# Causal attention with a binarized feed-forward: value matmuls in four column tiles, shared denominators, half-height masks, eight probability tiles

## The edit

A value step becomes one event for two steps: four numerator matmuls of 32 stationary columns for each step, each in a column tile of its own, then denominator matmuls with 32 columns of ones (outside the first block, those of both steps in four column tiles; in the first block, two tiles, one step after the other). Each gets a PSUM bank. The causal mask is added by matmuls of 64 rows and 64 columns, in the same array mode as the scores. There are eight probability tiles in place of four. Numerators leave PSUM in one VectorE operation; the denominators in two copies or a copy and two additions. V is stored without the columns of ones, the rows of Wo are permuted, and the planner's costs and choices are changed, so the order of events is new.

```diff
-NPT = 4
+NPT = 8
-EARLY = 450.0
-QD = 25
-SLACK = {"B": 1200, "N": 500}
-V0 = 10
-VS = 7
+EARLY = 354.0
+MASK = 60.0
+B_SCORE, B_STAY, B_MANY, B_ONE, B_FILL = 349.0, 56.0, 193.0, -143.0, 222.0
+QD = 34
+SLACK = {"B": 1574, "N": 1129}
+V0 = 4
+VS = 8
...
-                need.append((("num", g), 0))
+                need += [(("num", g), 0), (("dsum", g), 2 * MM)]
...
+    def bias(self, kind, mode):
+        cost = SWITCH if mode != self.mode else 0.0
+        if kind == "scores":
+            return cost - B_SCORE
+        if kind == "pv":
...
+            if self.mode == 32:
+                return cost - B_STAY
+            return cost - (B_MANY if ready >= 2 or self.n_score - self.n_pv >= NPT else B_ONE)
+        return cost - (B_FILL if mode == self.mode else 0.0)
...
# pe_prog, scores
-                for n in (ev[1], ev[1] + 1):
-                    if banded:
-                        for eh in range(2):
-                            o = (n % 2) * 1024 + eh * 512 + (STEPS[n][2] - 4 * Ts) * 128
-                            mm = e.matmul(psS[:, o:o + 128], ident, maskt, start=False, stop=True)
-                        mm.then_inc(SEM["score"], 1)
+                    for q in range(2 if banded else 0):
+                        for eh in range(2):
+                            r = slice(64 * eh, 64 * eh + 64)
+                            o = (n % 2) * 1024 + eh * 512 + c0 + 64 * q
+                            mm = e.matmul(psS[:, o:o + 64], maskt[r, 128 * q:128 * q + 128],
+                                          maskt[r, 256:320], start=False, stop=(q == 1))
+                    mm.then_inc(SEM["score"], 1)
# pe_prog, pv
-                if k == 0 and g > 0:
-                    e.wait_ge(SEM["num_ev"], 4 * g)
-                vt = v_tile(P // 4 % 2, k)[:, (P % 4) * 192:(P % 4) * 192 + 192]
-                for eh in range(2):
-                    mm = e.matmul(psP[:, eh * 512 + c0:(eh + 1) * 512],
-                                  vt[:, eh * 64:eh * 64 + 128],
-                                  pt[n % NPT][:, eh * 512 + c0:(eh + 1) * 512],
-                                  start=(k == 0), stop=(k == 4 * Ts + 3))
-                mm.then_inc(SEM["pv"], 1)
+                if k0 == 0 and g > 0:
+                    e.wait_ge(SEM["num_ev"], g)
+                for n in (n0, n0 + 1):
...
+                    for q in range(4):
+                        eh, c = q % 2, 64 * (q % 2) + 32 * (q // 2)
+                        mm = e.matmul(psN[32 * q:32 * q + 32, c0:512], vt[:, c:c + 32],
+                                      pt[n % NPT][:, eh * 512 + c0:(eh + 1) * 512],
+                                      start=(k == 0), stop=(k == 4 * Ts + 3))
+                if k0 == 0 and g > 0:
+                    e.wait_ge(SEM["den_ev"], 3 * g)
+                for n in (n0, n0 + 1):
...
+                    for eh in range(2):
+                        q = eh if Ts == 0 else 2 * (n % 2) + eh
+                        mm = e.matmul(psD[32 * q:32 * q + 32, c0:512], onesb[:, 0:32],
+                                      pt[n % NPT][:, eh * 512 + c0:(eh + 1) * 512],
+                                      start=(k == 0 or Ts > 0 and k == 1),
+                                      stop=(k == 4 * Ts + 3 or Ts > 0 and k == 4 * Ts + 2))
+                mm.then_inc(SEM["pv"], 2)
# dve_prog, end of a block
-                for eh in range(2):
-                    r = slice(64 * eh, 64 * eh + 64)
-                    e.tensor_scalar_mul(numb[g % 2][r, :], psP[r, eh * 512:(eh + 1) * 512],
-                                        2.0 ** 40).then_inc(SEM["num_ev"], 1)
-                for eh in range(2):
-                    to, frm = slice(64 * eh, 64 * eh + 64), slice(64 - 64 * eh, 128 - 64 * eh)
-                    e.tensor_copy(denb[g % 2][to, :], psP[frm, eh * 512:(eh + 1) * 512]).then_inc(
-                        SEM["num_ev"], 1)
+                e.tensor_scalar_mul(numb[g % 2], psN, 2.0 ** 40).then_inc(SEM["num_ev"], 1)
+            elif what == "dsum":
...
+                e.tensor_copy(den[0:64, :], psD[0:64, :]).then_inc(SEM["den_ev"], 1)
+                if first:
+                    e.tensor_copy(den[64:128, :], psD[0:64, :]).then_inc(SEM["den_ev"], 2)
+                else:
+                    e.wait_ge(SEM["den_ev"], 3 * g + 1)
+                    e.tensor_tensor(den[64:128, :], den[0:64, :], psD[64:128, :], ALU.add).then_inc(
+                        SEM["den_ev"], 1)
+                    e.tensor_tensor(den[0:64, :], den[0:64, :], psD[64:128, :], ALU.add).then_inc(
+                        SEM["den_ev"], 1)
```

More of the change, by code:

```diff
@@ L183, in start @@
             job("SP", "w2_store", (i,), [("w2_sign", i)], 2, 560, 128 << 10)
+        job("POOL", "ones_f", (), [("pv", NST - 2)], 2, 200)
         job("POOL", "wo_load", (), [("pv", last_step(11, 3) - 1)], 4, 600, 4 << 20)
@@ L214, in begin_at @@
         elif k == "Z":
-            need = [("w2_sum", NFC - 1)]
+            need = [("w2_sum", NFC - 1), ("ones_f",)]
         elif k == "W":
@@ L272, in pe_choice @@
             if all(x in ended for x, _ in need):
-                found.append((max([self.t] + [ended[x] - d for x, d in need]), 0, "scores"))
+                at = max([self.t] + [ended[x] - d for x, d in need])
+                found.append((at + self.bias("scores", 64), 0, "scores", at))
         n = self.n_pv
@@ L276, in pe_choice @@
             P, Ts, k = STEPS[n]
-            need = [(("exp", n), 0), (("exp", n + 1), 0)]
+            need = [(("exp", n), 0), (("exp", n + 1), MM)]
             if P % 4 == 0 and k >= 4 * Ts:
@@ L281, in pe_choice @@
                 g = P * NBLK + Ts - 1
-                need.append((("num", g), 0))
+                need += [(("num", g), 0), (("dsum", g), 2 * MM)]
             if all(x in ended for x, _ in need):
-                found.append((max([self.t] + [ended[x] - d for x, d in need]), 1, "pv"))
+                at = max([self.t] + [ended[x] - d for x, d in need])
+                found.append((at + self.bias("pv", 32), 1, "pv", at))
         f = self.fill_choice()
         if f is not None:
-            found.append((f[0], 2, f[3]))
-        return min(found, key=lambda x: x[:2]) if found else None
+            found.append((f[0] + self.bias("fill", 32 if f[3][0] == "N" else 128), 2, f[3], f[0]))
+        if not found:
+            return None
+        x = min(found, key=lambda x: x[:2])
+        return x[3], x[1], x[2]
+    def bias(self, kind, mode):
[3 more added lines that the diff above has]
+        if kind == "pv":
+            ready = sum(("exp", self.n_pv + 2 * i + 1) in self.ended and self.ended[("exp", self.n_pv + 2 * i + 1)] <= self.t
+                        for i in range(4) if self.n_pv + 2 * i + 1 < NST)
+            if self.mode == 32:
+                return cost - B_STAY
+            return cost - (B_MANY if ready >= 2 or self.n_score - self.n_pv >= NPT else B_ONE)
+        return cost - (B_FILL if mode == self.mode else 0.0)
     def to_mode(self, mode):
@@ L314, in scores @@
         P, Ts, k = STEPS[n]
-        ends = []
         for m in (n, n + 1):
@@ L318, in scores @@
                 self.t = max(self.t, self.ended[("exp", m - 2)])
[L319 to L324, removed]
+            self.t += step_cols(m) * MM / 512 + (MASK if k >= 4 * Ts else 0)
+            self.over(("scored", m), self.t + (215 if k >= 4 * Ts else 350))
         self.over(("scores", n), self.t)
         for m in (n, n + 1):
-            self.over(("scored", m), ends[m - n] + (215 if k >= 4 * Ts else 350))
-            self.job("ACT", "exp", (m,), [("scored", m), ("pv", m - 4 - m % 2) if m >= NPT else None,
+            self.job("ACT", "exp", (m,), [("scored", m), ("pv", m - NPT - m % 2) if m >= NPT else None,
                                           ("n_root", ("B", P, Ts)) if STEPS[m][2] == 0 else None], 1,
@@ L333, in pv @@
         self.n_pv += 2
[L334 to L337, removed]
+        self.to_mode(32)
+        self.emit("pv", n)
+        P, Ts, k = STEPS[n]
+        if n and k == 0:
+            self.t = max(self.t, self.ended[("dsum", P * NBLK + Ts - 1)] - 2 * MM)
+        a, b = step_cols(n), step_cols(n + 1)
+        self.t += (a + b + (a + b if Ts == 0 else max(a, b))) * MM / 512
         self.over(("pv", n), self.t)
-        P, Ts, k = STEPS[n + 1]
         if n + 1 == last_step(P, Ts):
@@ L344, in pv @@
             self.job("DVE", "num", (g,), [("grouped", g)] + old, 0)
-            self.job("ACT", "den", (g,), [("num", g)], 2)
+            self.job("DVE", "dsum", (g,), [("grouped", g)] + old, 0)
+            self.job("ACT", "den", (g,), [("dsum", g)], 2)
             self.job("POOL", "att", (g,), [("num", g), ("den", g), ("att_store", g - 2) if g >= 2 else None], 1)
@@ L487, in script_choice @@
             if n == 0:
-                need.append(("num", NG - 1))
+                need += [("num", NG - 1), ("dsum", NG - 1)]
         else:
@@ L545 @@
 SEM_NAMES = (
```

(82 more changed lines are left out.)

12 lines of the change are left out of this document (3 added, 9 removed).

## What the kernel has to compute

```python
# x: (16, 2048, 1024) f32; H = 16 heads of 64; rotary Q and K
Q, K, V = heads(x @ Wq.T), heads(x @ Wk.T), heads(x @ Wv.T)
Q, K = rope(Q), rope(K)
logits = where(causal, Q @ K.T / 8, -inf)
attn = softmax(logits) @ V @ Wo.T
x = layernorm(x + attn)
bw = lambda w: mean(abs(w), axis=1, keepdims=True) * sign(w)
h = gelu(x @ bw(w1).T + b1)          # w1: (4096, 1024)
x = layernorm(x + h @ bw(w2).T + b2) # w2: (1024, 4096)
```

## The kernel as it stood

| | |
|---|---|
| time, median of 3 | 2027.12 us (2022.06 to 2033.67) |
| the profiled execution | 2022.97 us, span 2021.4 us on the slowest core |
| spans of the cores | 2004.6 to 2021.4 us, granted clock 0.986 to 0.993 |
| TensorE busy | 1891.7 us (94%), 9732 matmuls |
| VectorE busy | 1054.2 us (52%) |
| ScalarE busy | 930.5 us (46%) |
| GpSimd busy | 417.1 us (21%) |
| from 300 to 600 us (attention) | TensorE 270.12, VectorE 236.79, ScalarE 224.47 us of 300 |

### One profiled run, no edit

One profiled execution on the slowest core, in us unless ns is written; L12 is line 12 of the kernel. 1 busy time (PEld: TensorE's weight loads), 2 busy tenths in 40 slices (PEclk: granted clock), 3 DMA queues, 4 the chain that ended last, 5 costly groups with the idle time before them and its releaser, 6 DMA issues.

```text
span 2021.4 us, 33025 instructions; the slowest of 8 cores (2004.6 to 2021.4 us)
## 1 busy us (share of the span) xinstructions
PE 1891.7 (94%) x9732; PEld 820.8 (41%) x9732; DVE 1054.2 (52%) x1828; ACT 930.5 (46%) x1092; POOL 417.1 (21%) x471
## 2 busy tenths in 40 slices
PE   4999999989898999889899999999999999999998
PEld 1333333333333333333344444444444444444443
DVE  3677878887868886777632423324233242331203
ACT  1567777878666887788742030220302203022130
POOL 1121112222323443232421111101111021110000
PEclk9999999999999999999999999999999999999999
DMA  8242234346233335322431321212212121120101
GB/s 141 70 101 65 77 81 104 85 109 143 92 78 93 98 94 131 109 71 67 148 126 63 104 73 63 84 56 101 74 63 83 61 97 53 63 73 32 63 1 63
DMA packets 86554, 169.51 MB, mean 84 GB/s; under 512 B 14448, under 2 KB 55664, under 8 KB 84720
## 3 DMA queue, kind: packets, MB, share of 16 engines
q1 hardware_dynamic: 79904, 144.32, 22.2%
q0 software_dynamic: 6480, 23.07, 7.0%
HBM read 127.49 MB, written 46.14 MB: 86 GB/s over the span
## 4 chain that ended last, share of the span: by engine, by line
PE 77%; DVE 6%; issue 6%; ACT 5%; DMA 4%; SPq 2%; POOL 0%; DVEq 0%; ACTq 0%; POOLq 0%
PE psS L1031 22%; PE psP L1055 19%; PE psP L1014 9%; PE psF L929 7%; PE psS L991 6%; PE psF L966 5%; ACT AR L1077 4%; PE psF L937 4%; DMA AR<-AR 3%; PE psF L1055 3%; SPq L735 2%; DVE AR L1216 2%; PE psS L1000 2%; DVE AR L1212 2%; DVE AR L1130 1%
## 5 line engine op out<-in xcount | busy, mean ns | idle before, releaser
L1077 ACT ACTIVATE AR<-psS,cols 128x1024 bf16<-128x1024 f32 (+3 forms) x640 | 593.9, 981 | 207.1 <-PE psS L991 104.3
L1111 ACT ACTIVATE AR<-psS,b1s,a 128x512 bf16<-128x512 f32 x256 | 198.7, 777 | 734.6 <-PE psS L1031 734.6
L1031 PE MATMUL psS<-AR 128*128 128x512 bf16 x2048 | 458.7, 379 | 1.2 <-DVE AR L1298 1.2
L1055 PE MATMUL psP<-AR 128*128 128x512 fp8e4 x1792 | 391.3, 379 | 0.0
L1014 PE MATMUL psP<-AR 128*128 128x512 bf16 (+3 forms) x1280 | 293.8, 356 | 16.0 <-DVE AR L1216 14.3
L929 PE MATMUL psF<-AR 128*128 128x512 bf16 x1024 | 267.3, 387 | 28.2 <-DMA AR<-wkp 17.0
L1031 PEld LDWEIGHTS psS<-AR 128*128 128x128 fp8e4 x2048 | 198.0, 98 | 230.1 <-issue 1.9
L1055 PEld LDWEIGHTS psP<-AR 128*128 128x128 bf16 x1792 | 174.5, 98 | 212.0 <-issue 5.1
L991 PE MATMUL psS<-AR 64*128 64x512 bf16 (+3 forms) x1280 | 204.9, 353 | 50.2 <-ACT AR L1077 39.6
L1306 DVE TENSOR_TENSOR AR<-psP,AR 128x1024 f32<-128x1024 f32 x28 | 34.3, 1225 | 366.2 <-PE psP L1055 366.2
L1014 PEld LDWEIGHTS psP<-AR 128*128 128x128 bf16 x1280 | 108.4, 99 | 140.0 <-issue 74.6
(11 more groups left out here) (73 smaller groups left out, 1618.1 us busy)
## 6 DMA issues: line engine op xcount, KB each, us to landing
AR<-AR SPq DMA_DIRECT2D x512, 32.0 KB, 1.9
AR<-w1p SPq DMA_DIRECT2D x32, 512.0 KB, 4.0
AR<-w2p SPq DMA_DIRECT2D x32, 512.0 KB, 4.0
AR<-xs SPq DMA_DIRECT2D x32, 512.0 KB, 4.1
x_d<-AR SPq DMA_DIRECT2D x32, 512.0 KB, 2.6
AR<-x_d SPq DMA_DIRECT2D x32, 512.0 KB, 3.7
y<-AR SPq DMA_DIRECT2D x32, 512.0 KB, 2.6
AR<-xp POOLq DMA_DIRECT2D x8, 1024.0 KB, 12.1
```

The lines of the kernel that those rows point to most:

```text
L1031: mm = e.matmul(psS[:, (fc % 4) * 512:(fc % 4 + 1) * 512], bw1[:, dc, fc * 128:(fc + 1) * 128], src[:, :, dc, :], start=(dc == 0), stop=(d ...
L1055: mm = e.matmul(ps[:, hf * 512:(hf + 1) * 512], h_fm[c][:, j * 128:(j + 1) * 128], bw2[c // 8][:, c % 8, hf * 512:(hf + 1) * 512], start=( ...
L1077: e.activation(pt[n % NPT].rearrange("p (e q) -> p e q", q=512)[:, :, c0:512], psS[:, o:o + 1024].rearrange("p (e q) -> p e q", q=512)[:, ...
L1111: e.activation(h_fm[fc], psS[:, (fc % 4) * 512:(fc % 4 + 1) * 512], AF.Gelu, bias=b1s[:, fc:fc + 1], scale=a1[:, fc:fc + 1]).then_inc(SEM[ ...
```

## Forecast, written ahead of the run

TensorE was taken to bound the kernel up to about 1095 us. The terms 52 - 13 + 12 + 10 gave about 60 us less, nearer 50 with VectorE holding some back: 1970 us, range 1938 to 2015.

## Measured

The edit saved 2.5% of the run time.

The kernel took 1976.55 us (median of 4; 1973.36 to 1978.29) against 2027.51 us before: 51 us less, a ratio of 0.9746 with a 95% interval of 0.9715 to 0.9777. The profiled execution's slowest core is core 0, with a span of 1971.8 us.

The account below looks back on a forecast made before the run.

Parts of the forecast that it names:

- Fewer rounds of value matmuls, 52 us: Attention's value matmuls: 848 rounds in place of 1088, 183 us in place of 235, if four column tiles run side by side.
- 100 to 150 more changes of mode, 11 to 16 us: TensorE in attention: values and fills no longer share an array mode; each change costs about 0.11 us.
- Masks at nothing either way: Causal mask matmuls: 0.23 us lost, but eight instructions in place of four, so put at nothing.
- The wait of the next block's values mostly goes, 12 us: Between blocks: most of the 13.4 us wait for VectorE goes, since numerators leave in one operation.
- A third of the scores' wait for Exp goes, 10 us: Scores in attention: of the 36.3 us that they wait for Exp, perhaps a third goes.
- VectorE's work stays as it is: Attention: VectorE's work is unchanged; at 79% busy it holds back some gain, making about 60 us nearer 50.
- Nothing behind attention: Feed-forward behind the attention span, which was put at up to about 1095 us: claimed untouched, no size given.
- It ends slower if column tiles run two at a time: Value matmuls: 1656 rounds in place of 1088, 123 us more less 22 of waits, about 2130 us; chance of slower 0.13.

## Looking back

### Why the prediction was right in total, and two of its terms were not

The main cause of the 51 us is less work for TensorE while attention runs. It was busy 58 us less up to the last value matmul (891.8 to 833.9 us, mean of four cores), and its idle time fell by only 8 us. With the three parts undone that shorten TensorE's queue or order it (shared denominators, small masks, the planner's choices) and the rest of the change left in, the kernel took 2033.09 us, 0.4% above the kernel before. A round, below, is the 0.216 us in which the array takes in 512 columns, whether one matmul fills it or four in column tiles.

- **Fewer rounds of value matmuls, 52 us: right.** The forecast was 1088 rounds down to 848, if four column tiles run side by side. In the trace four matmuls of 32 stationary columns and 512 moving ones take 0.22 us, the time of one, and a value event of two steps 0.66 us in place of 0.88. The page "TensorEngine Tiling (Array Packing)" of the Trainium skill, section "Theoretical Speedup", gives up to 4x for a dimension of 32 or less; this trace agrees. Undoing the sharing of denominators alone, which adds 240 rounds, made the value matmuls busy for 51.7 us more. The kernel's time rose by 21.7 us (the mean span of all cores by 23.9), as TensorE then waited less: its idle time fell by 10 us, and the busy time of scores and masks, in which short waits hide, by 7.
- **100 to 150 more changes of mode, 11 to 16 us: right in kind, a little high.** The order has 828 in place of 753, 75 more, about 8 us at 0.105 us each (four score matmuls, two rounds, take 0.54 us to the next matmul of another mode, in place of 0.43). The page "TensorEngine Tiling (Array Packing)" of the Trainium skill, section "Key Properties", says that a change of tiling mode drains TensorE; the 0.11 us more before a matmul of another mode agree with it. With the planner's old choices there were 968 changes, 13.9 us more busy time, and 1983.27 us, 6.7 us more than the full change.
- **Masks at nothing either way: wrong, the term that was mis-sized.** I took eight instructions for no cheaper than four. Four masks of 64 rows by 64 columns take 0.06 us, so a pair of steps pays 0.12 us for them in place of 0.23, 128 times. The kernel before with the new masks alone took 2007.82 us against 2024.73, a ratio of 0.9912 (0.9896 to 0.9928): 17 us, a third of the whole gain. TensorE's busy time fell by 18 us there. Exp waited 85.5 us for masked scores before and 48.3 us with the new masks, as each step's scores are now complete without a change of mode and without the other step; what that adds to the 17 us was not separated.
- **The wait of the next block's values mostly goes, 12 us: half right.** From 14.3 us before (13.4 from 100 us on) it fell to 7.9. The numerators no longer hold the next block up; what is left is the wait of the first denominators for the operations on the old ones.
- **A third of the scores' wait for Exp goes, 10 us: wrong.** It rose, on core 1 from 39.6 to 47.0 us. A part comes with the shorter queue: with the same order of events but denominators not shared, it was 40.5 us in a stage 31 us longer. The queue is not all of it: with the three parts undone the stage was as long as before and the wait still 47.0 us. What raises it there stays open. All idle time fell by 8 us, where the forecast for the two waits was 22.
- **VectorE's work stays as it is: a little off.** Its busy time in attention fell by 29 us of 759 on core 1, some 11 of them at the end of a block, yet it was at work 77% of a stage that is shorter.
- **Nothing behind attention: 5 us off.** The part behind the last value matmul grew from 1006.0 to 1011.2 us. Eight fewer of the transposing matmuls are done ahead (24 in place of 32), and TensorE waits 4.1 us in place of 1.2 for the copy of the first ones.
- **It ends slower if column tiles run two at a time: ruled out** by the 0.22 us for four.

On cores 1, 3, 5 and 7 these are 58 us of busy time and 8 of idle time less and 5 us more behind attention: 61 us. The kernel's time, that of its slowest core, fell by 51 us, and so did the mean span of all cores over all executions (2015.1 to 1964.5 us). The 10 us between are not a gain lost on the way: the four cores were the fastest four in the one execution that was profiled. The rows of its first four cores:

```profile
core 0: 1971.8 us, clock 0.981
core 1: 1957.2 us, clock 0.984
core 2: 1970.3 us, clock 0.982
core 3: 1960.1 us, clock 0.987
```

In two of the other three executions core 1 was the slowest or within 1 us of it (1976.3 and 1973.2 us), so no fixed set of cores is the slow one. The clock is a loss that the forecast did not have: in the mean of all cores and executions the granted clock was 0.989 before and is 0.984 now, and 0.5% of 1965 us is an estimate of 10 us at most. Why the new kernel is granted less was not tried; with the planner's old choices it was 0.989 again.

That the total came out near the forecast (1970 us for 1976.55) is thus partly luck: a missed gain of 17 us for the masks stands against 14 us of waits that did not go, 5 us behind attention and the clock.

What stays open: the value of eight tiles by themselves. The full change with four tiles took 2001.65 us, 25 us more, but its order of events is another one, and ScalarE's waits for a free tile hardly differ (9.6 us in place of 7.9).

### What to carry to other kernels

Count TensorE's time in rounds of the array and in changes of mode, from start-to-start times in the timeline, not in instructions: here 240 rounds at 0.216 us, less 75 changes at 0.105 us, and 128 pairs of masks at 0.11 us make 58 us, which is what TensorE's busy time fell by, though single parts, when undone, came out up to 11 us off. A part that looks like a side effect, here the mask that stays in the mode of the scores, deserves its own line in the sum, since it also decides when the next engine may begin. When the bounding engine's queue is cut while two others work at three quarters of the time or more, let the waits for them grow rather than shrink: of the 52 us of value matmuls that shared denominators take away, 22 us reached the kernel's time. And before an account on a few cores of one execution is compared with the kernel's time, see where these cores lie among all of them: here four fast ones showed 10 us that were not there.

### What the runs showed of the hardware

- Column tiles run independently, and a matmul can overtake one that stands before it in the program. With denominators in tiles 0 and 1 alone, two numerator matmuls of the next event started at 531.63 us, before two denominator matmuls that precede them (531.84 us); the trace does not name tiles, but by the kernel's code they are those of tiles 2 and 3. It saved no time: the tiles with the most to do set the pace, and 52 us of added half-filled rounds made the value matmuls busy for 51.7 us more.
- A single stall costs more than itself. In the kernel after, core 1, VectorE waited 7.2 us for a transfer at 746 to 753 us (the exchange of halves for the rotary embedding), with it TensorE had almost nothing to do for 5 us, and then it worked for some 5 us at a granted clock of 0.52, which is close to the level of 1.2 GHz. Windows of 5 us, TensorE's busy time first after the length, the granted clock third from the end:

```profile
745.00:750.00 5.00, 3.16 (x39) 1.59 (x39) 1.32 (x2) 2.13 (x4) 3.51 (x2) 1.00 0.98 164
750.00:755.00 5.00, 0.06 (x1) 0.09 (x2) 1.44 (x3) 0.00 (x0) 0.06 (x1) 0.80 0.64 233
755.00:760.00 5.00, 5.00 (x13) 1.74 (x14) 3.94 (x10) 1.35 (x2) 0.94 (x2) 0.52 0.41 106
760.00:765.00 5.00, 4.96 (x26) 1.96 (x25) 2.63 (x5) 1.04 (x2) 2.26 (x4) 1.00 0.96 186
```

  From 755 to 760 us 13 matmuls fill the time in which the next window runs 26. A weight transfer of 512 KB was issued at 745.05 us; that it held the exchange up is likely and was not tried.
